# The feed forward's value products: from one VectorE instruction to a ScalarE copy and a GpSimd product

**Trace summary.** The page is one execution under the profiler, slowest core; times in us unless marked ns, Lnnn a source line. Parts: engine busy times, 40 slices in busy tenths (PEclk is TensorE's granted clock), DMA queues, the critical chain, the costliest instruction groups (busy, mean ns, idle before and its releaser), DMA issues. The chain is left out here.

```text
span 2166.9 us, 66488 instructions
## 1 busy us (share of the span) xinstructions
PE 2057.4 (95%) x27540; PEld 1246.3 (58%) x27540; DVE 1941.1 (90%) x2648; ACT 1661.6 (77%) x2046; POOL 1146.1 (53%) x506
## 2 busy tenths in 40 slices
PE   7999999996899999999999999999999999999985
PEld 3433333332566666666666666666666666666663
DVE  7799999634999999999999999999999999999984
ACT  2456565684778888888888888888888888888873
POOL 2100000004676676677667767766766776776650
PEclk8899999998999999999999999999999999999998
DMA  5111200000111111112111111111211111111111
GB/s 145 31 34 34 81 9 7 2 1 25 31 51 31 51 51 41 42 32 60 45 37 49 34 51 53 39 42 31 60 50 39 34 41 51 51 51 31 31 31 30
DMA packets 55009, 88.77 MB, mean 41 GB/s; under 512 B 16373, under 2 KB 37683, under 8 KB 54707
## 3 DMA queue, kind: packets, MB, share of 16 engines
q1 hardware_dynamic: 54707, 84.46, 14.0%
HBM read 29.51 MB, written 4.19 MB: 16 GB/s over the span
## 5 line engine op out<-in xcount | busy, mean ns | idle before, releaser
L1056 POOL TENSOR_TENSOR prod_s<-qk_n,tab 128x1024 f32<-128x1024 f32 x192 | 450.7, 2370 | 474.0 <-DVE qk_n L1211 474.0
L1501 PE MATMUL pj<-wqkv_sb,xs 128*128 128x512 f32 x1152 | 566.9, 615 | 11.6 <-ACT xs L1360 4.7
L1151 POOL TENSOR_TENSOR rnorm<-ssum,minus_half 128x32 f32<-128x32 f32 x96 | 521.2, 5430 | 10.9 <-issue 9.3
L705 ACT ACTIVATE probs<-st 128x1024 f32<-128x1024 f32 (+3 forms) x320 | 273.7, 894 | 172.0 <-PE st L792 90.6
L625 DVE TENSOR_REDUCE mpart<-sc 128x1 f32<-128x512 f32 (+3 forms) x560 | 337.6, 668 | 34.0 <-PE sc L770 16.3
L1501 PEld LDWEIGHTS pj<-wqkv_sb,xs 128*128 128x128 f32 x1152 | 197.0, 191 | 168.8 <-issue 153.2
L1225 DVE TENSOR_TENSOR prod_c<-prod_c,prod_s 128x1024 f32<-128x1024 f32 x192 | 235.0, 1224 | 3.5 <-POOL prod_s L1056 0.2
L1218 DVE TENSOR_TENSOR prod_c<-qk_n,tab 128x1024 f32<-128x1024 f32 x192 | 234.6, 1222 | 4.0 <-POOL tab L1144 0.7
L1371 ACT ACTIVATE squares<-pj 128x1024 f32<-128x1024 f32 x192 | 197.4, 1028 | 40.4 <-PE pj L1501 40.4
L1199 DVE TENSOR_REDUCE ssum<-squares 128x16 f32<-128x1024 f32 x192 | 224.6, 1211 | 2.9 <-ACT squares L1371 2.9
L1510 PEld LDWEIGHTS tb<-ident,prod_c 128*128 128x128 f32 x1536 | 176.9, 141 | 72.6 <-issue 62.2
(11 more groups left out here) (158 smaller groups left out, 3627.9 us busy)
## 6 DMA issues: line engine op xcount, KB each, us to landing
v_odd<-v_even SPq DMA_DIRECT2D x96, 384.0 KB, 3.5
v_odd<-v_even SPq DMA_DIRECT2D x96, 128.0 KB, 3.4
wqkv_sb<-in_L_ffn_Wqkv_dram SPq DMA_DIRECT2D x18, 512.0 KB, 3.6
q_rows<-q_parts SPq DMA_DIRECT2D x48, 96.0 KB
k_rows<-k_parts SPq DMA_DIRECT2D x9, 384.0 KB
wo_sb<-in_L_ffn_Wo_dram SPq DMA_DIRECT2D x6, 512.0 KB, 4.3
rot<-const_rot_dram SPq DMA_DIRECT2D x1, 2048.0 KB, 11.0
w_sb<-in_L_ffn_W_dram SPq DMA_DIRECT2D x6, 341.0 KB
```

What stands on the lines that cost most here:

```text
L705: a.activation(probs[n % 2][:, 2 * r:2 * r + 2, off:BANK], st_bank[r][:, :, off:BANK], ACT.Exp, scale=float(DK) ** -0.5).then_inc(exp_done ...
L1056: eng.tensor_tensor(dst[:, :, ::-1, :], src, table.broadcast_to([P, HEADS, 2, DIM_HEAD // 2]), ALU.mult).then_inc(sin_done[p], 1)
L1151: g.tensor_tensor(rnorm[:].rearrange("p k h -> p (k h)"), ssum[:].rearrange("p k h -> p (k h)"), minus_half[:, 0:2 * HEADS], ALU.pow).then ...
L1501: last = pe.matmul(pj[:, r * BANK:(r + 1) * BANK], xs[s][:], wqkv_sb[:, cols], start=True, stop=True)
```

**Timings so far.**

| | us |
|---|---|
| median of 3 runs | 2167.08 (2164.88 to 2168.90) |
| the profiled execution, its own time | 2168.69 |
| span of its profile | 2166.9 |
| PE busy | 2057.4 (95%) |
| DVE busy | 1941.1 (90%) |
| ACT busy | 1661.6 (77%) |
| POOL busy | 1146.1 (53%) |

**Task.**

```python
def ffn_layer(x, g, bln, W1, b1, W2, b2):
    mu = x.mean(-1, keepdims=True)
    var = ((x - mu) ** 2).mean(-1, keepdims=True)
    xn = (x - mu) / jnp.sqrt(var + 1e-05) * g + bln
    hg = xn @ W1 + b1
    a, gate = jnp.split(hg, 2, -1)
    return a * jax.nn.gelu(gate, approximate=False) @ W2 + b2
for i in range(DEPTH):                       # DEPTH = 6
    x = attn_layer(shift_tokens(x), ...) + x
    x = ffn_layer(shift_tokens(x), ln_g[i], ln_b[i], W1[i], b1[i], W2[i], b2[i]) + x
```

**Modification.** For each group of features ScalarE now runs, right behind the Gelu, a second activation (Identity with the bias) from the value bank into `hid`; a new semaphore `valued` says that the bank is taken, and TensorE's next group and scores wait for that one. GpSimd multiplies `hid` with `gate` in place: group 0 behind the tables of slot 0, groups 1 and 2 behind the sines of slots 0 and 1. VectorE's instruction goes.

```diff
@@ semaphores
-            gate_full, val_full, gated, hid_made = (per(x, NF) for x in ("gate_full", "val_full", "gated", "hid_made"))
+            gate_full, val_full, gated, valued, hid_made = (
+                per(x, NF) for x in ("gate_full", "val_full", "gated", "valued", "hid_made"))
...
@@ -1157,11 +1158,18 @@
                         g.wait_ge(added[p], done(n - 1))
                         sine_product(g, p, s)
 
+                    def hidden(f, j):
+                        g.wait_ge(valued[j], done(f))
+                        g.wait_ge(gated[j], done(f))
+                        g.tensor_tensor(hid[j][0:FW[j], :], hid[j][0:FW[j], :], gate[j][0:FW[j], :],
+                                        ALU.mult).then_inc(hid_made[j], 1)
+
                     def ffn_power(f):
                         g.wait_ge(f_eps, done(f))
                         g.tensor_tensor(frstd[:], frstd[:], minus_half[:, 0:4], ALU.pow).then_inc(f_rstd, 1)
 
                     def chunk(l, c, live, fed):
+                        f, mlp = ffn_count(l, c, 2), 2 in fed
                         for k, on in enumerate(live):
                             n = count_of(l, c, k)
                             if joins(l, c) and k == 1:
@@ -1174,8 +1182,13 @@
                                 ffn_power(ffn_count(l, c, 1))
                             if 0 in on:
                                 make_table(n, l, tile_at(c, k, 0), parity(k, 0))
+                            if mlp and k == 0:
+                                hidden(f, 0)
+                            if 0 in on:
                                 sines(n, 1, parity(k, 0))
                                 sines(n, 0, parity(k, 0))
+                            if mlp and k in (0, 1):
+                                hidden(f, k + 1)
                             for m in outputs_at(l, c, k):
                                 power3(g, m)
 
@@ -1269,14 +1282,6 @@
                         v.scalar_tensor_tensor(out=fbias[:], in0=mv[:, :, 0], scalar=-1.0, in1=frstd[:],
                                                op0=ALU.mult, op1=ALU.mult).then_inc(f_bias, 1)
 
-                    def hidden(f, j):
-                        v.wait_ge(val_full[j], done(f))
-                        v.wait_ge(gated[j], done(f))
-                        v.wait_ge(f_out, done(f - 1))
-                        v.scalar_tensor_tensor(out=hid[j][0:FW[j], :], in0=f_bank[1][0:FW[j], :],
-                                               scalar=b1_col[0:FW[j], 0, j:j + 1], in1=gate[j][0:FW[j], :],
-                                               op0=ALU.add, op1=ALU.mult).then_inc(hid_made[j], 1)
-
                     def out_stats(m):
                         v.wait_ge(l_full, m + 1)
                         stats3(v, m, tiles_of(out_bank[m]))
@@ -1304,8 +1309,6 @@
                             if 1 in on:
                                 normalise(n - 1, 0, parity(k, 1))
                                 cosines(n - 1, 0, parity(k, 1))
-                            if mlp and k in (1, 2):
-                                hidden(f, k)
                             if 1 in on:
                                 normalise(n - 1, 1, parity(k, 1))
                             if joins(l, c) and k == 0:
@@ -1336,7 +1339,6 @@
                                 denominators(n - 2)
                             if mlp and k == 0:
                                 v.wait_ge(ffn_loaded, 16 * FFN_LOADS * ffn_layers(l, c))
-                                hidden(f, 0)
                             if k == 3 and 1 in fed:
                                 ffn_bias(f + 1)
                             if 2 in on:
@@ -1440,6 +1442,10 @@
                         a.wait_ge(hid_made[j], done(f - 1))
                         a.activation(gate[j][0:FW[j], :], f_bank[0][0:FW[j], :], ACT.Gelu,
                                      bias=b1_col[0:FW[j], 1, j:j + 1]).then_inc(gated[j], 1)
+                        a.wait_ge(val_full[j], done(f))
+                        a.wait_ge(f_out, done(f - 1))
+                        a.activation(hid[j][0:FW[j], :], f_bank[1][0:FW[j], :], ACT.Identity,
+                                     bias=b1_col[0:FW[j], 0, j:j + 1]).then_inc(valued[j], 1)
 
                     def chunk(l, c, live, fed):
                         f, mlp = ffn_count(l, c, 2), 2 in fed
@@ -1587,7 +1593,7 @@
                             pe.wait_ge(f_xn, done(f))
                         else:
                             pe.wait_ge(gated[j - 1], done(f))
-                            pe.wait_ge(hid_made[j - 1], done(f))
+                            pe.wait_ge(valued[j - 1], done(f))
                         for k, full in ((0, gate_full), (1, val_full)):
                             col = (FF if k == 0 else 0) + FO[j]
                             pe.matmul(f_bank[k][0:FW[j], :], w1_sb[:, col:col + FW[j]], xn[:], start=True,
@@ -1673,7 +1679,7 @@
                                     pe.wait_ge(f_xn, done(f))
                                 if mlp and k in (1, 2):
                                     pe.wait_ge(gated[k], done(f))
-                                    pe.wait_ge(hid_made[k], done(f))
+                                    pe.wait_ge(valued[k], done(f))
                                 if mlp and k == 3:
                                     pe.wait_ge(y_made, chunk_done(f))
                                 scores(n - 2, first_of_layer(c, k, 2), parity(k, 2))
```

More of the change, by code:

```diff
@@ L969, in sandwich_kernel @@
                 "scalar": (shifted, halo_made, *squared, *copied, v_made, *turn_taken, exped, pt_taken, pv_taken,
-                           f_shifted, f_rows, f_xn, *gated),
+                           f_shifted, f_rows, f_xn, *gated, *valued),
                 "tensor": (*proj_full, *turn_full, sc_full, pt_full, pv_full, wo_full,
```

**After the run.** The kernel needs nearly the same time, 0.49% more.

The kernel with the change took 2178.56 us (median of 8 runs, 2174.47 to 2180.28), beside 2169.55 us for the kernel before (8 runs, 2164.88 to 2172.47): a ratio of 1.0049, with a 95% interval of 1.0037 to 1.0062 (the two medians alone give 1.0042). It is slower by about half a per cent, where 2159 us was forecast.

The account below looks back on a forecast made before the run. The prediction took TensorE, busy 98 per cent through the layers, to set the time. From 2167 us it took 10 for closed waits and added 2 at the end: 2159 us, range 2147 to 2172.

Parts of the forecast that it names:

- the wait for the feature matmuls: TensorE's next feature matmuls wait for hid, 12.5 us in 23 waits; closing the gap wins 8 to 11 us over 22 chunks.
- ScalarE has room for 50 us: ScalarE's new copies cost 50 us of busy time, which fits in its 14 per cent of idleness.
- The cost of one product: One of GpSimd's 72 new products takes about 1.2 us, judged by prod_s at 2.35 us for 1024 columns.
- The loop through GpSimd: GpSimd's loop through a tile goes from 13.8 us to 15.0 with the product, still within a tile of 15.9.
- the products run beside instructions that read PSUM: VectorE's savings start prod_s earlier, so GpSimd's product runs beside PSUM reads; given as why slowing was less likely.
- the rival: GpSimd and VectorE hold each other up in SBUF; TensorE waits some 1 us a chunk, 2190 us; slower given chance 0.17.
- The end, 2 us: In the last chunks nothing covers the longer way through two engines: about 2 us lost.

**Why the prediction was wrong.**

**The main cause.** The kernel became 9 us slower because GpSimd's new products read SBUF at the moment when VectorE adds up the rotated queries (`prod_c`), which also reads both its inputs from SBUF. The sum then takes 2.2 us instead of 1.22, in two slots of each chunk. In the kernel before, TensorE's transposes started 1.3 to 1.5 us behind the end of the sum (1455.23 against 1453.78 in the rows below); behind the first delayed sum 0.2 us of that were left, and behind the second TensorE waited, by 0.7 us a chunk and 14 us in all. With a power of the same length in the place of each product, which leaves the gating out and touches 6 columns instead of 512, the sum took 1.22 us again and the kernel 2157.8 us instead of 2178.6, which is 10 us under the 2167.7 us of the kernel before. So sharing SBUF costs about 20 us, and no cost of GpSimd's time itself shows: with no instruction in that place at all the kernel took 2157.1 us.

The page SBUF — State Buffer of the Trainium skill, in its section "SBUF: two separate sides", says that VectorE and GpSimd share a pair of ports which is locked and not divided: between a VectorE instruction with two SBUF inputs and a GpSimd one that reads SBUF, the first to start has it until it ends, and the other is blocked. This case's trace agrees for products: the sum began 0.16 us behind the product, ended 1.09 us behind the product's end, and took 2.21 us; `rnorm`, started while that sum ran, took 6.42 instead of 5.43. It does not agree for GpSimd's power: in the kernel before, VectorE's sum and product that began while a `rnorm` was under way took 1.23 and 1.22 us, and a sum beside the power of six columns took 1.22 us too. There the measurement decides. The rows of the kernel before:

```profile
1452.40 5.43 POOL L1151 TENSOR_TENSOR rnorm<-ssum,minus_half 128x32 f32<-128x32 f32 x1
1452.55 1.23 DVE L1225 TENSOR_TENSOR prod_c<-prod_c,prod_s 128x1024 f32<-128x1024 f32 x1
...
1453.69 1.22 DVE L1218 TENSOR_TENSOR prod_c<-qk_n,tab 128x1024 f32<-128x1024 f32 x1
...
1455.23 1.04 PE L1510 MATMUL tb<-ident,prod_c 128*128 128x128 f32 x8
```

**That TensorE sets the time, and the wait for the feature matmuls can be won: right.** The prediction put 8 to 11 us on it. By the starts of TensorE's matmuls it gave back 12.1 us, a little more, and with ScalarE's copies and VectorE still multiplying the kernel took 2154.1 us, a ratio of 0.9936 (0.9917 to 0.9956) to the kernel before.

**That ScalarE has room for 50 us: right.** The same kernel shows it, with ScalarE busy 1700 us instead of 1662.

**The cost of one product, 1.2 us: right. The loop through GpSimd, 15.0 us against a tile of 15.9: too short.** The product took 1.27 us. The loop's sum of 4.70 + 5.43 + three times 1.22 + 1.2 us took every term undisturbed. Between the two delayed sums, from one `rnorm` at 1457.44 to the next at 1473.99, it came to 16.55 us, where the kernel before had 15.89: `rnorm` took 6.42 us, held up by the sum, and `qk_n` 1.68, held up by the table product. With the power in the product's place `rnorm` took 5.50 and the loop 15.69 us.

**That the products run beside instructions that read PSUM, because VectorE's savings start the sine products earlier: wrong, and this is the step that failed.** The prediction had the rival in its hands, the table product that took 1.63 us instead of 0.72 beside the softmax product, and put it aside. The sums stood beside the products instead, and took 2.2 us each.

VectorE's saving could not part the two. The sine products start when `qk_n` is done, and VectorE's own row up to the sum (two reductions, a clamp, two softmax instructions that read PSUM) starts then as well. The sum followed 4.8 us behind the start of the sine products in the kernel before (1447.74 to 1452.55) and in the changed one (1451.56 to 1456.37), and the sine products take 4.7 us. Whatever is put behind them on GpSimd lands on the sum, however early they start: with powers in the place of the products they began 10.7 us behind the `rnorm` of their slot, 1.1 us earlier than before, and the power still stood 0.3 us ahead of the sum.

In the changed kernel most of the saving was lost as well. VectorE saved 1.5 us by the two instructions that went before the sine products, and these began only 0.1 us earlier (11.65 us behind `rnorm` instead of 11.75), as here:

```profile
1180.83 1.76 POOL L1145 TENSOR_TENSOR tab<-rot,qk_scales 128x256 f32<-128x256 f32 x1
...
1182.12 1.55 DVE L1224 TENSOR_TENSOR qk_n<-raw,rnorm 128x1024 f32<-128x1024 f32 x1
1182.55 2.25 POOL L1164 TENSOR_TENSOR hid<-hid,gate 114x512 f32<-114x512 f32 x1
1183.71 2.18 DVE L1231 TENSOR_TENSOR prod_c<-qk_n,tab 128x1024 f32<-128x1024 f32 x1
```

Group 0's product held up the product with the cosines (2.18 instead of 1.22). `qk_n` (1.55 instead of 1.22) was held up by the table product, which now meets the softmax product in this slot, and it took 1.55 us with powers in the place of the products too. Per chunk VectorE gave up three instructions of 0.75 us, and about 3.3 us were added to four others that had not been touched. Group 0's part of this is harmless by itself: with the product of group 0 alone on GpSimd the kernel took 2153.1 us.

**The size of that rival: too high.** The rival was that GpSimd and VectorE hold each other up in SBUF, and it is what happened. The prediction gave 2190 us for it, with 1 us of waiting a chunk on top of an unchanged time. TensorE's new wait was 0.7 us a chunk, and the gain of 12 us was kept beneath it.

**The end, 2 us: right in kind, 1.3 us in size.** In the last chunk nothing covers the way through two engines. TensorE's wait for the last `hid` was 1.04 us before, and after:

```profile
2161.97 0.69 ACT L1447 ACTIVATE hid<-sb,b_col 113x512 f32<-113x512 f32 x1 [0.17 <-PE sb L1599]
2162.74 1.26 POOL L1164 TENSOR_TENSOR hid<-hid,gate 113x512 f32<-113x512 f32 x1 [1.55 <-ACT hid L1447]
2164.25 2.81 PE L1615 MATMUL sb<-hid,w_sb 114*128 114x512 f32 x6 [2.31 <-POOL hid L1164]
```

Another 2.3 us appeared once where the loop over the layers ends, in every kernel in which ScalarE makes the copies: ScalarE stands still for 2.2 us there, waiting for nothing that the profile shows. What causes it was not tried.

**What to carry to other kernels.**

An instruction moved to GpSimd is free in time only if it does not meet a VectorE instruction that it can hold up, above all one with two SBUF inputs: look at what VectorE runs in the very microsecond where the move will put it, and count the delay on both sides, since VectorE loses what GpSimd takes. One stretched row in the trace before (here the table product, 1.63 instead of 0.72 us) is enough to price such a meeting. If a change joins two moves, price each alone: here ScalarE's half was worth 14 us and GpSimd's half took 23 to 25 (from 2154.1 to 2178.6 us, the kernel before having been 1.9 us faster beside the first).

**What the runs showed of the hardware.**

- GpSimd's product of 512 columns made a VectorE sum wait until it had ended (2.21 instead of 1.22 us), while GpSimd's power, though it lasted 1.31 us, let the same sum run in 1.22 us. How long a GpSimd instruction lasts does not tell how long it keeps VectorE out.
- The blocking goes both ways: `rnorm`, which reads 32 columns and takes 5.43 us, took 6.42 when it started behind a waiting VectorE sum. So a power is held up by VectorE, though it did not hold VectorE up.
- A VectorE instruction with one SBUF input can be held up too: with no instruction in the products' place, a clamp of 128x32 in place that started while the second sine product ran took 2.19 us instead of 0.18 and ended as that product ended.
- Whoever started first went on: the product 0.16 us ahead of the sum held the sum up, and the table product 0.07 us behind the softmax product (1445.30 against 1445.23) was itself held up, to 1.75 us.
